# Two attention layers of a graph network: the weighted sum of the values moves from three VectorE additions to TensorE's accumulation in PSUM

## The chip, the cores and the metric

The kernel runs on one core of a Trainium2 chip. Its engines have short names in the profile: PE is TensorE (PEld its weight loads), DVE is VectorE, ACT is ScalarE, POOL is GpSimd, SP is SyncE. The metric is the device time of one execution in microseconds (us).

## The reference

Four graph layers run in sequence over 3125 nodes of 256 features and 53125 edges, sorted by destination. The change touches the two middle layers, which are attentions over each node's incoming edges. The first of them (4 heads, hd = 64) computes

```python
mod_k = K[src] + 0.2 * rel[:, None, :]
scores = jnp.einsum('ehd,ehd->eh', Q[dst], mod_k) / D ** 0.5
ex = jnp.exp(scores - seg_max[dst])
w = ex / segment_sum(ex, dst)[dst]
agg = segment_sum(w[:, :, None] * V[src], dst)
```

The second (8 heads, hd = 32) does the same with `key_j = k[src] + edge_attr @ We`, and takes its softmax over all edges together.

## The kernel before

`attend(nc, S, A, layer)` runs each of these two layers. Nodes stand in 25 blocks of 128, one node for each partition, ordered by degree. The work goes in steps: one step takes one block of 128 nodes and four incoming edges of each (QE = 4 rows). In this run a layer has 120 steps, in 15 turns of a loop of AQ = 8 steps. The softmax is a running one: `S["m"]` holds the highest score of a node so far, `S["l"]` the sum of the weights, and `S["big"][:, b, D:D2]` the weighted sum of the values; each step rescales the old sum and adds its four rows.

The engines work on each step k as follows.

- **SP** loads the step's record `rec` (node numbers, masks, block number) into one of RING = 8 slots (L1577), once the slot's last step has been used up (`s_done`).
- **POOL** gathers, by indirect DMA, the key and value rows of four neighbours into `ring[k]` (L1618; each row has 256 key and 256 value features). In layer 2 it also gathers the edge features (L1595). In the first ROW_TURNS = 12 turns of layer 1, POOL also scatters the sorted edge features that layer 2 will need, five scatters in a turn (L781). SP loads what these need (L768 to L770) at the start of the turn, after the scatters of the last turn have landed, and only then the records of the new turn.
- **ACT** makes the one-hot rows of the edge types in layer 1, four steps ahead (L1646, L1649), copies the turned features (L1638), and at the step's end takes the exponential of the scores (L1664), which writes the weights `w` to PSUM.
- **PE** forms the keys in PSUM `psX`, two buffers: edge part (L1688), the turning of later features (L1675), and the gathered key rows, added by a product with the identity (L1693).
- **DVE** multiplies the keys by the query (`prod`, L1764), reduces to scores (L1770), masks, takes the maximum (L1782) and subtracts it (L1786). Between these it works on the values of the step before: it weights the four value rows into `terms` (L1708), adds rows 2 and 3 to 0 and 1 (L1712), rescales the old sum into PSUM `so_far` (L1715), and adds the last two rows, the second time back to `S["big"]` (both L1719).

An engine's instructions run in the order in which they are written; semaphores order the engines. `Chain` is DVE's own counter: `put` counts an instruction, `until` waits for one. `hold` is a wait followed by an empty instruction. `block_of` reads the step's block number from `rec` into a register.

## Time and profile before

| | |
|---|---|
| median of 3 executions | 4426.8 us (4426.5 to 4433.76) |
| the profiled execution | 4430.44 us, its span 4428.7 us |
| busy over the span | DVE 3251.2 us (73%), POOL 2971.0 (67%), PE 2703.4 (61%), PEld 1441.3, ACT 719.2 (16%) |
| mean granted TensorE clock | 0.784 of full speed |
| layer 1's steps (`attend`, layer 1) | from about 1822 to 2604 us of the span |
| layer 2's steps (`attend`, layer 2) | from about 2839 to 3626 us of the span |

The two layers that the change touches take 35% of the span. Busy time is an average over stages with other limits, and a busy PE isn't one at its peak: at half clock the same products show as twice the busy time. Where an engine waits, a row names what ended the wait.

### The profile page before, as it was taken

To read this page: it belongs to the slowest core of one execution; us is meant where nothing else is said; L and a number is where in the kernel's file an instruction comes from. 1 tells how busy PE (TensorE), PEld (TensorE's weight loads), DVE (VectorE), ACT (ScalarE), POOL (GpSimd) and SP (SyncE) were. 2 spreads that over 40 slices of the span, in tenths; PEclk is the share of its full clock that TensorE was granted. 3 is DMA by queue.
4 is the path that set the end of the run, shared out by engine and by line. 5 is a ranking of instruction groups with operands and counts; after the bars stand their busy time and mean duration, and the time that the engine had idled before them with its cause. 6 is when DMAs were issued, how large, how long until landed. Compare 5 with 4: busy or idle time off the path is not lost. (4 is left out here: it accounts for less than half of the span.)

```text
span 4428.7 us, 52906 instructions
## 1 busy us (share of the span) xinstructions
PE 2703.4 (61%) x11454; PEld 1441.3 (33%) x11454; DVE 3251.2 (73%) x7572; ACT 719.2 (16%) x2122; POOL 2971.0 (67%) x2929
## 2 busy tenths in 40 slices
PE   4244578888887799566666657588888853000007
PEld 4144332222222688233333334344444432000004
DVE  7497458888888233498999976489998986666664
ACT  0011110000000233233333321111111102000004
POOL 0477667776666577677777737677777745777772
PEclk8555799999999899777787878778888866555558
DMA  3235346666665333466666633366666643444441
GB/s 159 36 113 152 78 122 178 178 175 173 173 173 153 73 61 63 114 173 171 173 171 176 200 70 71 99 188 187 188 185 187 186 111 78 111 108 108 108 106 40
DMA packets 408930, 594.52 MB, mean 134 GB/s; under 512 B 267146, under 2 KB 273430, under 8 KB 407806
## 3 DMA queue, kind: packets, MB, share of 16 engines
q0 software_dynamic: 185552, 519.27, 42.5%
q1 hardware_dynamic: 223278, 74.01, 7.1%
q8 instruction: 51, 0.84, 0.1%
q14 instruction: 49, 0.40, 0.0%
HBM read 532.97 MB, written 59.26 MB: 134 GB/s over the span
## 5 line engine op out<-in xcount | busy, mean ns | idle before, releaser
L1106 POOL DMA_INDIRECT edge_ring<-tab,edge_rec x480 | 469.6, 978 | 146.2 <-issue 136.2
L1688 PE MATMUL edge_psX<-edge_w_edge,edge_featT 64*128 64x256 f32 x1920 | 446.7, 456 | 194.1 <-DVE edge_prod L1764 191.4
L2028 POOL DMA_INDIRECT state<-tab,edge_rec x480 | 453.8, 945 | 155.4 <-issue 145.9
L1693 PE MATMUL edge_psX<-state,ident 128*128 128x512 f32 x720 | 451.8, 761 | 101.5 <-DMA state<-tab,edge_feat 92.1
L1135 PE MATMUL edge_psX<-state,ident 128*128 x720 | 380.0, 638 | 139.7 <-DVE edge_ring L1163 139.6
L1618 POOL DMA_INDIRECT state<-tab,edge_rec x360 | 351.8, 977 | 159.9 <-issue 103.3
L1688 PEld LDWEIGHTS edge_psX<-edge_w_edge,edge_featT 64*128 64x128 f32 x1920 | 301.4, 219 | 467.8 <-issue 407.3
L1618 POOL DMA_INDIRECT state<-tab,edge_feat x360 | 349.1, 970 | 109.7 <-issue 104.8
L2201 PE MATMUL gate_psA<-ident,gate_w_nat 128*128 128x128 f32 x8 | 2.0, 428 | 631.8 <-DMA gate_w_nat<-in_L_gnn_W_ih 631.8
L1163 DVE TENSOR_TENSOR edge_ring<-edge_psX,edge_ring 128x1024 f32<-128x1024 f32 x240 | 293.8, 1224 | 74.1 <-PE edge_psX L1142 44.1
L781 POOL DMA_INDIRECT sorted_d<-update_row_out,update_row_idx x200 | 237.2, 1186 | 91.8 <-issue 59.7
L1764 DVE TENSOR_TENSOR edge_prod<-edge_psX,state 128x1024 f32<-128x1024 f32 x240 | 294.0, 1225 | 0.0
L1770 DVE TENSOR_REDUCE edge_cat<-edge_prod 128x16 f32<-128x1024 f32 (+1 forms) x240 | 290.6, 1211 | 0.0
L1142 PE MATMUL edge_psX<-edge_w_edge,edge_featT 64*128 64x512 f32 x960 | 273.6, 647 | 0.0
L1693 PEld LDWEIGHTS edge_psX<-state,ident 128*128 128x128 f32 x720 | 155.2, 239 | 242.3 <-issue 121.9
L1135 PEld LDWEIGHTS edge_psX<-state,ident 128*128 128x128 f32 x720 | 118.9, 191 | 325.8 <-DVE edge_ring L1163 168.6
L1664 ACT ACTIVATE edge_psW<-edge_cat 128x20 f32<-128x20 f32 (+1 forms) x240 | 47.6, 198 | 1085.8 <-DVE edge_cat L1786 1085.8
L1675 PE MATMUL edge_psT<-ident,edge_feat 128*64 128x128 f32 (+1 forms) x732 | 151.0, 322 | 116.2 <-ACT edge_feat L1649 93.6
L1708 DVE TENSOR_TENSOR edge_terms<-state,edge_psW 128x1024 f32<-128x1024 f32 x180 | 218.3, 1213 | 0.0
L2201 PEld LDWEIGHTS gate_psA<-ident,gate_w_nat 128*128 128x128 f32 x8 | 1.6, 224 | 632.2 <-DMA gate_w_nat<-in_L_gnn_W_ih 632.2
L532 POOL DMA_INDIRECT state<-in_edge_sr,rank_edge_i x128 | 156.2, 1220 | 50.6 <-issue 44.7
L1103 POOL DMA_INDIRECT edge_feat<-in_edge_attr,edge_rec x120 | 118.2, 985 | 92.8 <-DMA edge_rec<-rec_d 69.3
(439 smaller groups left out, 6360.9 us busy)
## 6 DMA issues: line engine op xcount, KB each, us to landing
sorted_d<-state SPq DMA_DIRECT2D x7, 2380.0 KB
state<-src_rows SPq DMA_DIRECT2D x25, 562.5 KB
state<-low_rows SPq DMA_DIRECT2D x25, 562.5 KB
state<-tab,edge_rec POOLq DMA_INDIRECT x840, 3.0
edge_ring<-tab,edge_rec POOLq DMA_INDIRECT x600, 3.7
update_row_out<-in_edge_attr SPq DMA_DIRECT2D x40, 156.2 KB
edge_rec<-rec_d SPq DMA_DIRECT2D x364, 8.0 KB, 3.0
state<-tab,edge_feat POOLq DMA_INDIRECT x360
```

The lines of the kernel that those rows point to most:

```text
L781: pool.indirect_dma_start(out=self.S["sorted_d"][:, :], out_offset=bass.IndirectOffsetOnAxis(ap=self.idx[:, k, j:j + 1], axis=0), in_=self ...
L1106: pool.indirect_dma_start(out=ring[:, k, s, :], out_offset=None, in_=S["tab0"][:, :], in_offset=bass.IndirectOffsetOnAxis(ap=rec[:, k, R_S ...
L1135: pe.matmul(psX[:, 2 * h + i, :], S["ident"][:, :], blk(S["big2"], b), start=True, stop=False)
L1142: last = pe.matmul(psX[:, 2 * h + i, :], featT[lo:lo + ED, k % 2, h, :], w_edge[lo:lo + ED, :], start=(h == 1 and i == 1), stop=True)
L1163: dve.tensor_tensor(both, psX[:, 2 * h:2 * h + 2, :], both, ALU.add).then_inc(s_xr, 1)
L1618: pool.indirect_dma_start(out=ring[k][:, s, :], out_offset=None, in_=S[f"tab{layer}"][:, :], in_offset=node_of(k, s)).then_inc(s_g[k], 16)
L1688: pe.matmul(psX[k % 2][:, s % 2, s // 2, :], featT[lo:lo + ED, k % 4, s // PAIR, :], w_edge[lo:lo + ED, :], start=(s < 2), stop=False, ski ...
L1693: last = pe.matmul(psX[k % 2][:, a, :, :], S["ident"][:, :], ring[k % RING].rearrange("p (c a) f -> p a c f", a=2)[:, a, :, 0:D], start=Fa ...
L1708: return dve.tensor_tensor(terms[:, :, :].rearrange("p s (h d) -> p s h d", h=heads), vals, bc(w[:, 0:QE, :], 3, [P, QE, heads, hd]), ALU. ...
L1764: dve.tensor_tensor(prod[:, :, :].rearrange("p (c a) d -> p a c d", a=2), psX[k % 2][:, :, :, :], blk(S["big"], b)[:, 0:D].unsqueeze(1).un ...
L1770: scored = step.put(dve.tensor_reduce(score[:, 0:QE, :].rearrange("p s h -> p (s h)"), prod[:, :, :].rearrange("p s (h d) -> p (s h) d", d ...
L2028: pool.indirect_dma_start(out=ring[:, k, s, :], out_offset=None, in_=S["tab3"][:, :], in_offset=bass.IndirectOffsetOnAxis(ap=rec[:, k, R_S ...
```

## The change

The buffer `terms` and the additions `halve` and `add_half` are gone. `weigh` writes the weighted values back into the ring, in place, and counts `s_terms`. `decay` still writes the rescaled old sum to PSUM. Then PE adds the four weighted rows onto that with four products with the identity (`add_terms`, 256 columns each), and ACT copies the finished sum from PSUM to `S["big"]` (`write_sum`, counts `s_acc`). For that ACT now reads the block number itself in each step. A slot's record is loaded when `s_acc` says that its last step's sum was written. On DVE the weighing and the rescaling now stand ahead of the step's product, behind the wait for the exponential of the step before.

```diff
@@ -1544,7 +1544,6 @@
...
-        terms = ph.sb("terms", [P, QE, D])
...
@@ -1573,7 +1572,7 @@
...
                 def load(t, q, at):
                     k = q % RING
-                    sp.wait_ge(s_done[k], uses(t, q, RING))
+                    sp.wait_ge(s_acc, t * AQ + (q + 2))
...
@@ -1648,7 +1647,19 @@
...
+                def block_of(q, t=None):
+                    k = q % RING
+                    if t is not None:
+                        hold(act, s_rec[k], uses(t, q, RING) * 16)
+                    return act.value_load(rec[0:1, k, BLOCK:BLOCK + 1], min_val=0, max_val=NB - 1)
+
+                def write_sum(t, k, b):
+                    hold(act, s_sum, t * AQ + (k + 1))
+                    act.activation(blk(S["big"], b)[:, D:D2], so_far, ACT.Copy).then_inc(s_acc, 1)
+
                 act.nop().then_inc(s_exp, 1)
+                act.nop().then_inc(s_acc, RING)
+                act.wait_ge(s_wr, 1)
                 n = turns(act)
                 if layer == 1:
                     for q in range(AHEAD):
@@ -1656,12 +1667,17 @@
                 for k in range(TURNED):
                     copy_features(0, k)
                 with nc.Fori(0, n, engines=[act.engine], hint_back_edge=True) as t:
+                    b = block_of(RING - 1)
                     for k in range(AQ):
                         copy_features(t, k + TURNED)
                         if layer == 1:
                             one_hots(t, k + AHEAD)
+                        write_sum(t, k, b)
+                        if k < AQ - 1:
+                            b = block_of(k, t)
                         act.wait_ge(s_cat, t * AQ + (k + 1))
                         act.activation(w, cat[:, k % 2, :, :], ACT.Exp).then_inc(s_exp, 1)
+                write_sum(n, 0, block_of(RING - 1))
...
@@ -1675,7 +1691,14 @@
...
+                def add_terms(t, k, at):
+                    pe.wait_ge(s_terms, t * (2 * AQ) + (2 * k + 2))
+                    for s in range(QE):
+                        last = pe.matmul(so_far, S["ident"][:, :], ring[at][:, s, D:D2], start=False, stop=(s == QE - 1), skip_group_check=True)
+                    last.then_inc(s_sum, 1)
+
                 pe.wait_ge(s_wr, 1)
+                pe.matmul(so_far, S["ident"][:, :], w_edge[:, :], start=True, stop=True).then_inc(s_open, 1)
...
@@ -1694,6 +1717,8 @@
...
                         last.then_inc(s_x, 1)
+                        add_terms(t, k, (k - 1) % RING)
+                add_terms(n, 0, RING - 1)
...
@@ -1705,34 +1730,14 @@
...
                 def weigh(at):
                     vals = ring[at][:, :, D:D2].rearrange("p s (h d) -> p s h d", h=heads)
-                    return dve.tensor_tensor(terms[:, :, :].rearrange("p s (h d) -> p s h d", h=heads), vals,
-                                             bc(w[:, 0:QE, :], 3, [P, QE, heads, hd]), ALU.mult)
-
-                def halve():
-                    return dve.tensor_tensor(terms[:, 0:2, :], terms[:, 0:2, :], terms[:, 2:4, :], ALU.add)
-
-                def decay(acc):
-                    return dve.tensor_tensor(so_far.rearrange("p (h d) -> p h d", h=heads), acc.rearrange("p (h d) -> p h d", h=heads),
-                                             bc(w[:, QE, :], 2, [P, heads, hd]), ALU.mult)
-
-                def add_half(to, i):
-                    return dve.tensor_tensor(to, so_far, terms[:, i, :], ALU.add)
-
-                def last_values(step, t, k, at, b):
-
-                    dve.wait_ge(s_exp, t * AQ + (k + 1))
+                    dve.tensor_tensor(vals, vals, bc(w[:, 0:QE, :], 3, [P, QE, heads, hd]), ALU.mult).then_inc(s_terms, 1)
+
+                def decay(t, k, b):
+                    dve.wait_ge(s_acc, t * AQ + (k + RING))
+                    dve.nop(nofuse=True)
                     acc = blk(S["big"], b)[:, D:D2]
...
-                    dve.nop().then_inc(s_done[at], 1)
+                    dve.tensor_tensor(so_far.rearrange("p (h d) -> p h d", h=heads), acc.rearrange("p (h d) -> p h d", h=heads),
+                                      bc(w[:, QE, :], 2, [P, heads, hd]), ALU.mult).then_inc(s_terms, 1)
...
                 dve.nop().then_inc(s_wr, 1)
                 dve.nop().then_inc(s_xr, 2)
-                for k in range(RING - 1):
-                    dve.nop().then_inc(s_done[k], 1)
+                dve.wait_ge(s_open, 1)
                 n = turns(dve)
                 with nc.Fori(0, n, engines=[dve.engine], hint_back_edge=True) as t:
...
@@ -1755,44 +1759,43 @@
...
-                        at = (k - 1) % RING
                         mask = rec[:, k % RING, R_MASK:R_MASK + QE].bitcast(F32) if layer == 1 else feat[:, k % RING, :, ED + 1]
-                        score, m = cat[:, k % 2, :, :], blk(S["m"], b)[:, 0:heads]
-                        acc, l = blk(S["big"], b_prev)[:, D:D2], blk(S["l"], b_prev)[:, 0:heads]
+                        score, m, l = cat[:, k % 2, :, :], blk(S["m"], b)[:, 0:heads], blk(S["l"], b_prev)[:, 0:heads]
+                        step.put(dve.tensor_scalar(score[:, QE, :], m, 0.0, None, ALU.add))
+                        hold(dve, s_exp, t * AQ + (k + 1))
+                        weigh((k - 1) % RING)
+                        decay(t, k, b_prev)
                         dve.wait_ge(s_x, t * AQ + (k + 1))
-                        step.put(dve.tensor_scalar(score[:, QE, :], m, 0.0, None, ALU.add))
                         dve.tensor_tensor(prod[:, :, :].rearrange("p (c a) d -> p a c d", a=2), psX[k % 2][:, :, :, :],
                                           blk(S["big"], b)[:, 0:D].unsqueeze(1).unsqueeze(1).broadcast_to([P, 2, QE // 2, D]), ALU.mult).then_inc(s_xr, 1)
-                        hold(dve, s_exp, t * AQ + (k + 1))
                         step.put(dve.tensor_tensor(l, l, w[:, QE, :], ALU.mult))
-                        weighted = step.put(weigh(at))
+                        b_next = block_of(k + 1, t) if k < AQ - 1 else None
                         dve.wait_ge(s_xr, t * AQ + (k + 3))
                         scored = step.put(dve.tensor_reduce(score[:, 0:QE, :].rearrange("p s h -> p (s h)"),
                                                             prod[:, :, :].rearrange("p s (h d) -> p (s h) d", d=hd), AX.X, ALU.add))
-                        b_next = block_of(k + 1, t) if k < AQ - 1 else None
-                        step.put(dve.tensor_reduce(tot[:, :], w[:, 0:QE, :].rearrange("p r h -> p h r"), AX.X, ALU.add))
-                        step.until(weighted)
-                        halved = step.put(halve())
-                        dve.nop().then_inc(s_done[at], 1)
+                        summed = step.put(dve.tensor_reduce(tot[:, :], w[:, 0:QE, :].rearrange("p r h -> p h r"), AX.X, ALU.add))
                         step.until(scored)
                         masked = step.put(dve.tensor_tensor(score[:, 0:QE, :], score[:, 0:QE, :], bc(mask, 2, [P, QE, heads]), ALU.add))
-                        decayed = step.put(decay(acc))
+                        step.until(summed)
+                        step.put(dve.tensor_tensor(l, l, tot[:, :], ALU.add))
                         step.until(masked)
                         dve.nop(nofuse=True)
-                        highest = step.put(dve.tensor_reduce(m, score.rearrange("p r h -> p h r"), AX.X, ALU.max))
-                        step.until(decayed)
-                        summed = step.put(add_half(so_far, 0))
-                        step.until(highest)
+                        step(dve.tensor_reduce(m, score.rearrange("p r h -> p h r"), AX.X, ALU.max))
                         dve.tensor_tensor(score, score, bc(m, 1, [P, ROWS, heads]), ALU.subtract).then_inc(s_cat, 1)
-                        step.put(dve.tensor_tensor(l, l, tot[:, :], ALU.add))
-                        step.until(summed)
-                        step(add_half(acc, 1))
                         b_prev, b = b, b_next
...
                 step = Chain(dve, s_v, n * CH + PRE)
-                last_values(step, n, 0, RING - 1, block_of(RING - 1))
+                b = block_of(RING - 1)
+                l = blk(S["l"], b)[:, 0:heads]
+                hold(dve, s_exp, n * AQ + 1)
+                weigh(RING - 1)
+                decay(n, 0, b)
+                step(dve.tensor_tensor(l, l, w[:, QE, :], ALU.mult))
+                step(dve.tensor_reduce(tot[:, :], w[:, 0:QE, :].rearrange("p r h -> p h r"), AX.X, ALU.add))
+                step(dve.tensor_tensor(l, l, tot[:, :], ALU.add))
+                dve.nop(nofuse=True)
         ph.close()
```

VectorE, the beginning of a step inside a turn of layer 1, before: `edge_prod` is the product with the query, `edge_terms` the weighted values.

```order
L1763 ISA
L1763 TENSOR_SCALAR edge_cat<-m 128x4
L1764 ISA
L1764 TENSOR_TENSOR edge_prod<-edge_psX,state 128x2x2x256
L1767 REGISTER_ALU
L1767 TENSOR_TENSOR l<-l,edge_psW 128x4
L1708 TENSOR_TENSOR edge_terms<-state,edge_psW 128x1024
```

The same place now (`state` stands for the ring's slots that lie in it, as well as for the sums and queries):

```order
L1764 ISA
L1764 TENSOR_SCALAR edge_cat<-m 128x4
L862 REGISTER_ALU
L1733 TENSOR_TENSOR state<-state,edge_psW 128x4x256
L1736 REGISTER_ALU
L1739 ISA
L1739 TENSOR_TENSOR edge_psS<-state,edge_psW 128x256
L1769 ISA
L1769 TENSOR_TENSOR edge_prod<-edge_psX,state 128x2x2x256
L1771 REGISTER_ALU
L1771 TENSOR_TENSOR l<-l,edge_psW 128x4
L1729 TENSOR_LOAD edge_rec
```

The weighing (L1708, now L1733) and the rescaling (L1739) moved ahead of the product, and the register load (L1729) now stands ahead of the reduction instead of behind it.

ScalarE, one step inside a turn of layer 1, before:

```order
L1638 ACTIVATE edge_featT<-edge_psT 128x256
L1646 ACTIVATE edge_away<-iota_c,edge_rec 128x64 x4
L1648 REGISTER_ALU
L1649 ACTIVATE edge_feat<-edge_away,ones 128x256
L1664 ACTIVATE edge_psW<-edge_cat 128x20
```

And now:

```order
L1637 ACTIVATE edge_featT<-edge_psT 128x256
L1645 ACTIVATE edge_away<-iota_c,edge_rec 128x64 x4
L1647 REGISTER_ALU
L1648 ACTIVATE edge_feat<-edge_away,ones 128x256
L1658 ISA
L1658 ACTIVATE state<-edge_psS 128x256
L1654 TENSOR_LOAD edge_rec
L1654 ISA x2
L1679 ACTIVATE edge_psW<-edge_cat 128x20
```

The writing of the sum and a register load now stand between the one-hot rows and the exponential, on an engine that keeps this order.

TensorE, one step inside a turn of layer 1, now (before, the row of L1697 and the one ahead of it are absent):

```order
L1707 REGISTER_ALU
L1711 MATMUL edge_psX<-edge_w_edge,edge_featT 128x256 x4
L1691 MATMUL edge_psT<-ident,edge_feat 128x128 x2
L1716 MATMUL edge_psX<-state,ident 128x512 x2
L1695 REGISTER_ALU
L1697 MATMUL edge_psS<-state,ident 128x256 x4
```

Four products of 256 columns are added at the end of the step, between its gathered keys and the next step's edge part.

## Rows read from the trace of the kernel before

**Rows 1.** Three stretches; columns: length, busy (count) by engine, PEclk, DMA share, GB/s

```profile
640.00:1420.00 780.00, 642.62 (x1820) 204.19 (x1818) 673.54 (x798) 43.70 (x114) 560.50 (x574) 0.99 0.62 175
1860.00:2580.00 720.00, 465.97 (x1584) 224.27 (x1585) 647.50 (x1572) 238.79 (x803) 512.49 (x511) 0.80 0.63 173
2860.00:3600.00 740.00, 622.15 (x1864) 331.68 (x1862) 674.14 (x1624) 102.24 (x246) 562.98 (x582) 0.83 0.67 187
```

**Rows 2.** POOL's first wait, 2900 to 3590 (total, times, longest); L1618's landing

```profile
POOL state L1618 <- issue: 96.3, 316, 0.3
...
DMA to landing us min/median/max: 3.3/3.8/6.3
```

**Rows 3.** Timeline around one turn's end in layer 1: start us, duration us

```profile
2218.31 1.20 POOL L781 DMA_INDIRECT sorted_d<-edge_row_out,edge_row_idx  x1 [0.30 <-issue]
...
2232.02 0.94 POOL L1618 DMA_INDIRECT state<-tab,edge_rec  x1 [2.23 <-DMA edge_rec<-rec_d]
...
2232.87 0.17 ACT L1664 ACTIVATE edge_psW<-edge_cat 128x20 f32<-128x20 f32 x1
...
2233.22 0.16 DVE L1767 TENSOR_TENSOR l<-l,edge_psW 128x4 f32 x1 [1.36 <-ACT edge_psW L1664]
```

**Rows 4.** Timeline of one step of layer 1

```profile
2212.96 1.23 DVE L1764 TENSOR_TENSOR edge_prod<-edge_psX,state 128x1024 f32<-128x1024 f32 x1
...
2214.16 1.22 DVE L1708 TENSOR_TENSOR edge_terms<-state,edge_psW 128x1024 f32<-128x1024 f32 x1
...
2214.33 1.14 PE L1688 MATMUL edge_psX<-edge_w_edge,edge_featT 64*128 64x256 f32 x8 [2.67 <-DVE edge_prod L1764]
...
2215.29 1.21 DVE L1770 TENSOR_REDUCE edge_cat<-edge_prod 128x16 f32<-128x1024 f32 x1
...
2215.67 1.88 PE L1693 MATMUL edge_psX<-state,ident 128*128 128x512 f32 x4
...
2217.19 0.42 DVE L1715 TENSOR_TENSOR edge_psS<-state,edge_psW 128x256 f32<-128x256 f32 x1
...
2217.99 0.17 DVE L1786 TENSOR_TENSOR edge_cat<-edge_cat,m 128x20 f32<-128x20 f32 x1
...
2218.19 0.19 ACT L1664 ACTIVATE edge_psW<-edge_cat 128x20 f32<-128x20 f32 x1 [3.91 <-DVE edge_cat L1786]
2218.31 0.37 ACT L1638 ACTIVATE edge_featT<-edge_psT 128x256 f32<-128x256 f32 x1
...
2218.85 1.23 DVE L1764 TENSOR_TENSOR edge_prod<-edge_psX,state 128x1024 f32<-128x1024 f32 x1
```

**Rows 5.** DVE's timeline: a turn's start and the loop's end, layer 1

```profile
2552.43 0.17 DVE L1763 TENSOR_SCALAR edge_cat<-m 128x4 f32 x1 [2.11 <-issue]
...
2600.61 0.16 DVE L1727 TENSOR_TENSOR l<-l,edge_psW 128x4 f32 x1 [1.08 <-issue]
```

**Rows 6.** PE's timeline near layer 2's start: the same place one step apart

```profile
2856.33 0.63 PE L1675 MATMUL edge_psT<-ident,edge_feat 128*64 128x128 f32 x4
...
2860.67 0.63 PE L1675 MATMUL edge_psT<-ident,edge_feat 128*64 128x128 f32 x4
```

**Rows 7.** Timeline of layer 2's first DMAs

```profile
2832.09 1.16 SPq L1570 DMA_DIRECT2D edge_w_edge<-in_L_gnn_We  x2
...
2836.86 32.91 SPq L1577 DMA_DIRECT2D edge_rec<-rec_d  x10
2839.36 0.98 POOL L1595 DMA_INDIRECT edge_feat<-sorted_d,edge_rec  x1 [14.17 <-DMA edge_rec<-rec_d]
```

**Rows 8.** Timeline of layer 2's end

```profile
3604.51 0.95 POOL L1618 DMA_INDIRECT edge_ring<-tab,edge_feat  x1 [0.30 <-issue]
...
3606.93 3.78 PE L1688 MATMUL edge_psX<-edge_w_edge,edge_featT 64*128 64x256 f32 x8
...
3615.47 1.23 DVE L1764 TENSOR_TENSOR edge_prod<-edge_psX,state 128x1024 f32<-128x1024 f32 x1
...
3625.26 0.42 DVE L1719 TENSOR_TENSOR state<-edge_psS,edge_terms 128x256 f32 x1
```

More of the change, by code:

```diff
@@ L1554, in attend @@
         psX = [ph.ps(f"psX{i}", [P, 2, QE // 2, D]) for i in range(2)]
-        s_rec, s_done, s_feat, s_g = ([ph.sem(f"{n}{k}") for k in range(RING)] for n in (
-            "rec_loaded", "quad_done", "feat_ready", "rows_loaded"))
-        s_w, s_v, s_T, s_fT, s_x, s_xr, s_cat, s_exp, s_wr, s_away = (ph.sem(n) for n in (
+        s_rec, s_feat, s_g = ([ph.sem(f"{n}{k}") for k in range(RING)] for n in ("rec_loaded", "feat_ready", "rows_loaded"))
+        s_w, s_v, s_T, s_fT, s_x, s_xr, s_cat, s_exp, s_wr, s_away, s_open, s_terms, s_acc, s_sum = (ph.sem(n) for n in (
             "weights_loaded", "dve_step", "feat_turned", "featT_ready", "keys_ready", "keys_read",
-            "scores_ready", "weights_ready", "w_edge_ready", "types_compared"))
+            "scores_ready", "weights_ready", "w_edge_ready", "types_compared",
+            "sums_open", "terms_ready", "sum_written", "sum_ready"))
         turns = lambda eng: eng.value_load(S[f"turns{layer - 1}"][0:1, 0:1], min_val=TURNS_MIN, max_val=NG_PAD // AQ)
-        CH = 12 * AQ
+        CH = 7 * AQ
         FEAT_INC = 1 if layer == 1 else 16
```

10 lines of the change are left out of this document (removed).

## The prediction

> **What bounds the kernel now.** I read the page first (which engines are busy, and when), then the windows by stage, then the waits of each stage, then the timeline of single steps. The page alone misleads: it shows DVE as the busiest engine, and the change takes work off DVE, but the question is what each of the two layers waits for.
>
> Layer 1, the 12 turns with scatters. POOL gathers four rows a step and scatters five more groups a turn. SP loads the next turn's records only after the scatters have landed, so POOL, which starts the fifth scatter at 2218.31, starts the next turn at 2232.02, after 2.23 us of waiting for records [rows 3]. This loop holds POOL and SP alone, and a shorter DVE step doesn't shorten it. Up to the fifth scatter a turn has 24 gathers and four scatters, which at 0.94 + 0.3 and 1.20 + 0.3 make 36 us; with the 13.7 from 2218.31 to 2232.02 a turn takes about 50.
>
> Layer 1, the last three turns. There are no scatters, and DVE holds the steps: one product starts 5.89 us after the last (2212.96 to 2218.85) [rows 4]. At a turn's start DVE loses another 2.11 us [rows 5].
>
> Layer 2. POOL issues five DMAs a step, and its longest wait is 0.3 us [rows 2]: it works without a pause. From the first issue at 2839.36 [rows 7] to the last at 3604.51 [rows 8] it takes 765 us for 120 steps, 6.38 us a step. DVE, with the step of above, and PE wait for it.
>
> So only the end of layer 1 and the two ends of layer 2 can gain. Elsewhere the change must not push another engine over POOL's pace.
>
> **DVE's new step**, in the order in which the change writes it, from [rows 4]. From the product's start to the reduction 1.23, and 0.05 for the hand-over (the reduction now follows the product directly; between the subtraction's end, 2218.16, and the exponential that waits for it the row shows 0.03). Reduction 1.21 + 0.05. The mask and the maximum are as small as the subtraction: 0.17 + 0.05 each. From the subtraction's start (2217.99) to the exponential's (2218.19) 0.20, the exponential 0.19, and from its end to DVE's next instruction 0.18 (2233.04 to 2233.22) [rows 3]. Weighing 1.13 (2214.16 to 2215.29), rescaling 0.42. Sum: 1.28 + 1.26 + 0.22 + 0.22 + 0.57 + 1.13 + 0.42 = 5.10 us. The three additions are gone, but the round trip to ACT (0.57), which the last addition and the product used to hide, now stands on DVE's path.
>
> **PE's new step.** Four products of 256 columns against the identity. The trace doesn't show this shape, but the gather of keys sends the same number of columns through the same weights in 1.88 us [rows 4]; that is the price at full clock. At half clock eight passes of 256 took 3.78 us [rows 8]. In layer 1 a step of PE is then 1.34 (edge part and turning, 2214.33 to 2215.67) + 1.88 + 1.88 = 5.10. In layer 2, from one turning to the next, all old work takes 4.34 [rows 6], and with the addition 6.22. That is under POOL's 6.38, by little.
>
> DVE's and PE's sides of a step now start together: the addition waits for the rescaling, and the next step's keys stand behind the addition in PE's queue. In layer 1 each side needs 5.10, and below that a step can't go. If ACT's writing of the sum (0.37 for 128x256 from PSUM [rows 4]) and its register load (at most 1.08, as DVE's at the loop's end [rows 5]) come late, it can reach the old 5.9. I take 5.4, nearer to the lower bound: the addition ends 2.0 after the product's start, the writing at 2.4, the register load at 3.5, and the scores are ready at 3.2 (1.28 + 1.26 + 0.44 + 0.17), so the exponential is 0.3 late.
>
> **The sum.** Layer 1: the stop for late records falls on a turn's sixth step, for the last time in the eleventh turn; from there DVE runs free, over 2 + 8 + 23 steps to the last product. Gain 33 x (5.89 - 5.40) = 16.2 us. Against that, the restart after the stop is dearer. From the stopped exponential to the next step's product it took 4.7 (5.89 less 1.20 from product to weighing); now weighing, rescaling and a whole step stand there, 1.55 + 5.4: 2.2 more. Ahead of the exponential the writing and the register load stand in ACT's queue, 1.5; and the first addition runs at half clock, 1.9. Together 5.6. Inside the 12 turns this has cover: restart to product 5, seven steps 37.8, the turn's boundary 1.8 (2.11 + 0.3 less the round trip), scores 3.2, in all 47.8 of 50. Net -10.6.
>
> Layer 1's last sum: before, from the last product's start to the last addition's end 10.2 us (3615.47 to 3625.68 in layer 2 [rows 8], the same code). Now 3.2 to the scores, 1.08 at the loop's end, 1.55, the addition 2.0, the writing 0.5: 8.3. Gain 1.9.
>
> Layer 2's beginning: the first records were issued at 2836.86, released by DVE after its memsets; SP's loads of the weights were done by 2833.25 [rows 7]. Now ACT releases them at once, and only SP's register load (about 1.08) stands between: 2834.4. POOL starts some 2.4 us earlier; I take 2.0.
>
> Layer 2's end: the last gather is issued at 3604.51, the last product starts at 3615.47, with PE at half clock [rows 8]. Now, with a landing of 3.8 [rows 2] and a gather of 1.9, it can start at 3610.2: gain 5.3, and 1.9 more behind it. But PE, at 6.22 plus a wait of about 0.9 a turn for DVE's boundary, has only 0.05 us a step to spare, so some lag remains at the end; I take off 2.5. Together -4.7.
>
> Sum: -10.6 - 1.9 - 2.0 - 4.7 = -19.2 us. On the profiled execution's own 4430.44 us this gives 4411.2. That execution lies 3.6 us over the median of the three runs, so for the median 4426.8 - 19.2 = 4408, rounded. About 0.2% (8.9 us) is what a measurement of this kernel can tell from no change. Bounds of the open costs: with a step of 5.10 (9.9 more) and no lag of PE (2.5 more) 4395; with a step of 5.9 (16.2 less) and no gain at layer 2's end 4429.
>
> **TensorE's clock** decides whether PE's prices hold. In the two layers PE was granted 0.80 and 0.83 on average; in the edge stage ahead of them 0.99, with PE busy 642.62 of 780 us [rows 1]. In an attention step PE stands 2.67 us for the product [rows 4]. After the change it has some 0.2 us of idle time in a step, so I expect the 2.4 GHz level almost throughout. The Trainium skill, "TensorE: Matmul & The Clock Gate", section "HAM oscillation — how this bites in real kernels", speaks against cheap products here: where short bursts alternate with waits, the clock falls in the waits and each burst starts at 1.2 GHz. By that rule alone the addition would cost 3.78 each time and the sum would be that of rival 2. The trace agrees where PE waited long, as at layer 2's end.
>
> **The rivals.**
> (1) A register load takes the place of the additions: ACT's delays the exponential, or DVE's own, now ahead of the reduction, delays that. Fully on the path it gives a step of 5.10 + 1.08 = 6.2, in layer 1 33 x 0.3 = +10, the restart 5.6, less 1.9, 2.0 and up to 4.7: +7 to +12, about 4436. With half of it on the path (5.65) the end is at -6 to -11, about 4418. For it: both loads stand ahead of what is waited for. Against it: before, a load stood between two instructions of DVE that kept their pace.
> (2) PE becomes the bound of layer 2, and the kernel slower. Its place is the addition between a step's gather and the next edge part; it decides when PE's mean step passes 6.38. At half clock the step is twice 6.22, 12.4, so 5% of the time at that level is enough. With 17%, half of what the trace shows now, the rate is 0.83/6.22 + 0.17/12.4, a step of 6.80: 120 x 0.42 = +50, less what layer 1 still gains: about 4470. For it: a margin of only 0.16 us. Against it: the clock was lost where PE waited, and the change fills the waits.
> (3) POOL paces the end of layer 1 too, and less than half of the 16 us comes: about 4420, within 0.2%. For it: five of its DMAs in a step are as dear as DVE's new step is. Against it: there are only four there, 5.0 us.
>
> **Chances.** My forecast (4395 to 4417) 0.56. Rivals (1) and (3) 0.24: 0.03 of it faster, 0.16 within 0.2%, 0.05 slower. Rival (2) 0.20: 0.03 within 0.2%, 0.17 slower. So faster 0.59, same 0.19, slower 0.22. The range 4394 to 4440 leaves out most of (2) and little else.
>
> **What would show it.** DVE's products 5.3 to 5.5 us apart in layer 1's last three turns (with (1) about 6); the turns with scatters as long as before; POOL in layer 2 still without waits beyond 0.3 us, and 2 us earlier at its start (with (2) it would wait for records); PEclk in both layers 0.93 or more; the addition 1.9 us from its first to its last product. The forecast is wrong if PE's step in layer 2 is over 6.4, or if idle time shows ahead of the exponential or the reduction.

## The result and the profile after

| | before | changed |
|---|---|---|
| median | 4428.62 us (6 runs) | 4381.88 us (6 runs, 4377.9 to 4386.0) |
| ratio, 95% interval | | 0.9892 (0.988 to 0.9905) |
| profiled execution, its span | 4430.44, 4428.7 us | 4381.48, 4379.6 us |

The change takes 47 us off. The forecast was 19 us (4408), with a range down to 4394: the direction was right, the size was not, and half of the gain came from a place that the forecast had fixed.

First the busy times of the changed kernel's span, by engine.

```profile
PE 2941.5 (67%) x13394; PEld 1721.9 (39%) x13394; DVE 3023.2 (69%) x6846; ACT 824.2 (19%) x2364; POOL 2943.4 (67%) x2929
```

DVE lost 228 us of work and PE gained 238, in the directions that the diff gives. POOL is the one to look at: its instructions are the same as before, and yet it is busy 27.6 us less.

The three stretches of [rows 1], changed kernel (length, busy and count by engine, PEclk, DMA share, GB/s; the last one ends 40 us earlier, since the layer ends 49 us earlier):

```profile
640.00:1420.00 780.00, 642.98 (x1822) 204.22 (x1820) 673.57 (x798) 43.30 (x113) 561.32 (x574) 0.99 0.62 175
1860.00:2580.00 720.00, 612.34 (x2528) 361.74 (x2528) 555.33 (x1272) 293.47 (x942) 498.73 (x512) 0.94 0.62 173
2860.00:3560.00 700.00, 677.97 (x2685) 445.16 (x2684) 547.51 (x1232) 150.23 (x350) 529.38 (x561) 1.00 0.68 190
```

The granted clock rose to 0.94 and 1.00 in the two layers. The next rows are from the changed kernel's timeline (start, duration): the eleventh turn's last scatter and the first gather of the next turn [rows 3], three products of layer 1's last steps [rows 4], layer 2's first DMAs [rows 7] and its end [rows 8].

```profile
2359.58 1.20 POOL L781 DMA_INDIRECT sorted_d<-edge_row_out,edge_row_idx  x1 [0.30 <-issue]
...
2373.68 0.95 POOL L1617 DMA_INDIRECT state<-tab,edge_rec  x1 [2.86 <-DMA edge_rec<-rec_d]
...
2556.51 1.23 DVE L1769 TENSOR_TENSOR edge_prod<-edge_psX,state 128x1024 f32<-128x1024 f32 x1 [0.38 <-PE edge_psX L1716]
...
2561.51 1.22 DVE L1769 TENSOR_TENSOR edge_prod<-edge_psX,state 128x1024 f32<-128x1024 f32 x1
...
2566.97 1.23 DVE L1769 TENSOR_TENSOR edge_prod<-edge_psX,state 128x1024 f32<-128x1024 f32 x1 [0.38 <-PE edge_psX L1716]
...
2802.53 1.16 SPq L1569 DMA_DIRECT2D edge_w_edge<-in_L_gnn_We  x2
...
2805.23 3.96 SPq L1576 DMA_DIRECT2D edge_rec<-rec_d  x7
...
2807.77 0.99 POOL L1594 DMA_INDIRECT edge_feat<-sorted_d,edge_rec  x1 [12.14 <-DMA edge_rec<-rec_d]
...
3559.25 0.95 POOL L1617 DMA_INDIRECT edge_ring<-tab,edge_feat  x1 [0.30 <-issue]
...
3566.96 1.22 DVE L1769 TENSOR_TENSOR edge_prod<-edge_psX,state 128x1024 f32<-128x1024 f32 x1 [1.33 <-PE edge_psX L1716]
...
3575.83 0.38 ACT L1658 ACTIVATE state<-edge_psS 128x256 f32 x1 [5.36 <-PE edge_psS L1697]
```

Laid beside the trace of before, the two profiled executions differ by 49.1 us, and they fall in these places:

| place | forecast | measured |
|---|---|---|
| POOL's loop in layer 1's turns with scatters, up to the last stop for records (2385.01 before, 2373.68 after) | 0 | -11.3 |
| restart after that stop, up to a product of DVE (2396.88 before, 2389.74 after) | +5.6 | +4.2 |
| DVE's 32 free steps, from that product to the last (2593.93 before, 2566.97 after) | -16.2 | -19.8 |
| layer 1's last sum | -1.9 | -1.0 |
| layer 2's beginning | -2.0 | -3.6 (2.1 of it from SP's records, 1.5 ahead of the layer) |
| POOL in layer 2, first to last issue: 765.2 before, 3559.25 - 2807.77 = 751.5 after | 0 | -13.7 |
| layer 2's end, last issue to the end: 21.2 before, 3575.83 + 0.38 - 3559.25 = 17.0 after | -4.7 | -4.2 |

The terms come to 49.4; the rest of the program gave 0.3 back. Two terms that the forecast set to nothing hold 25 of the 49 us, and both are POOL's. The groups of POOL's gathers into the six ring slots that lie in `state`, layer 1 and layer 2 (count, busy us, mean ns, idle time before), of the kernel before:

```profile
L1618 POOL DMA_INDIRECT state<-tab,edge_rec x360 | 351.8, 977 | 159.9 <-issue 103.3 <-DMA edge_rec<-rec_d 56.6
L1618 POOL DMA_INDIRECT state<-tab,edge_feat x360 | 349.1, 970 | 109.7 <-issue 104.8 <-DMA edge_rec<-rec_d 3.7 <-DMA edge_feat<-sorted_d,edge_rec 1.2
```

and of the changed kernel:

```profile
L1617 POOL DMA_INDIRECT state<-tab,edge_rec x360 | 341.9, 950 | 155.7 <-issue 100.9 <-DMA edge_rec<-rec_d 54.8
L1617 POOL DMA_INDIRECT state<-tab,edge_feat x360 | 340.4, 946 | 109.7 <-issue 106.3 <-DMA edge_rec<-rec_d 1.8 <-DMA edge_feat<-sorted_d,edge_rec 1.5
```

The mean fell by 24 to 27 ns, but the usual gather did not become shorter. In layer 2 of the kernel before, 562 of POOL's 602 DMA instructions took 0.94 to 0.99 us, and 40 took 1.06 to 1.46. Here is one of the 40 with its neighbours, from POOL's timeline of the kernel before:

```profile
3213.87 0.95 POOL L1618 DMA_INDIRECT state<-tab,edge_feat  x1 [0.30 <-issue]
3215.12 1.38 POOL L1618 DMA_INDIRECT state<-tab,edge_feat  x1 [0.30 <-issue]
3216.80 0.95 POOL L1595 DMA_INDIRECT edge_feat<-sorted_d,edge_rec  x1 [0.30 <-DMA edge_rec<-rec_d]
```

and what DVE did then:

```profile
3213.78 1.21 DVE L1770 TENSOR_REDUCE edge_cat<-edge_prod 128x32 f32<-128x1024 f32 x1
3214.91 0.18 DVE L1773 TENSOR_REDUCE edge_tot<-edge_psW 128x8 f32<-128x32 f32 x1
3215.00 0.68 DVE L1712 TENSOR_TENSOR edge_terms<-edge_terms 128x512 f32<-128x512 f32 x1
```

L1712 is `halve`, the addition of two of the four weighted rows onto the other two, with both inputs and the output in SBUF. The long gather begins 0.12 us after its start. Each of the 40 long instructions begins 0.04 to 0.43 us after the start of a halving, and the later it begins, the less it is long (0.04: 1.46, 0.12: 1.38, 0.25: 1.25, 0.43: 1.06): it is held until some 0.55 us of the halving's 0.68 are over. A gather that is already under way when a halving begins keeps its 0.95 us. Together the 40 are 13.3 us longer than usual ones, and POOL's layer 2 became 13.7 us shorter. In the changed kernel there is no halving, and none of the 602 is over 0.99 us.

### The profile page after: what moved, and what is told of

Same layout as the page of the kernel before. It is cut to its first block and busy times, and to the rows that moved or that the text cites. A ratio compares the mean times of both kernels' runs of the same rounds, so it can differ in the third digit from the quotient of the medians.

```text
span 4379.6 us, 57465 instructions
## 1 busy us (share of the span) xinstructions
PE 2941.5 (67%) x13394; PEld 1721.9 (39%) x13394; DVE 3023.2 (69%) x6846; ACT 824.2 (19%) x2364; POOL 2943.4 (67%) x2929
## 5 line engine op out<-in xcount | busy, mean ns | idle before, releaser
L2031 POOL DMA_INDIRECT state<-tab,edge_rec x480 | 453.8, 945 | 154.8 <-issue 145.9
L1617 POOL DMA_INDIRECT state<-tab,edge_rec x360 | 341.9, 950 | 155.7 <-issue 100.9
L1697 PE MATMUL edge_psS<-state,ident 128*128 128x256 f32 x1440 | 367.5, 400 | 72.1 <-DVE edge_psS L1739 72.1
L1711 PE MATMUL edge_psX<-edge_w_edge,edge_featT 64*128 64x256 f32 x1920 | 383.0, 404 | 2.6 <-ACT edge_featT L1637 2.6
L1697 PEld LDWEIGHTS edge_psS<-state,ident 128*128 128x128 f32 x1440 | 279.5, 199 | 212.7 <-DVE edge_psS L1739 151.7
L1716 PE MATMUL edge_psX<-state,ident 128*128 128x512 f32 x720 | 347.2, 605 | 12.0 <-DMA state<-tab,edge_feat 8.5
L1711 PEld LDWEIGHTS edge_psX<-edge_w_edge,edge_featT 64*128 64x128 f32 x1920 | 257.8, 191 | 113.5 <-issue 80.6
L1733 DVE TENSOR_TENSOR state<-state,edge_psW 128x1024 f32<-128x1024 f32 x180 | 219.7, 1221 | 119.3 <-ACT edge_psW L1679 118.1
L1135 PEld LDWEIGHTS edge_psX<-state,ident 128*128 128x128 f32 x720 | 119.0, 191 | 326.0 <-DVE edge_ring L1163 168.7
L1658 ACT ACTIVATE state<-edge_psS 128x256 f32 x242 | 92.5, 382 | 622.5 <-PE edge_psS L1697 622.5
L1118 ACT ACTIVATE edge_featT<-edge_psT 128x256 f32<-128x256 f32 x120 | 46.0, 383 | 792.3 <-PE edge_psT L1131 792.3
L532 POOL DMA_INDIRECT state<-in_edge_sr,rank_edge_i x128 | 155.8, 1217 | 50.4 <-issue 44.5
```

Source lines behind the costliest of these rows:

```text
L1135: pe.matmul(psX[:, 2 * h + i, :], S["ident"][:, :], blk(S["big2"], b), start=True, stop=False)
L1617: pool.indirect_dma_start(out=ring[k][:, s, :], out_offset=None, in_=S[f"tab{layer}"][:, :], in_offset=node_of(k, s)).then_inc(s_g[k], 16)
L1697: last = pe.matmul(so_far, S["ident"][:, :], ring[at][:, s, D:D2], start=False, stop=(s == QE - 1), skip_group_check=True)
L1711: pe.matmul(psX[k % 2][:, s % 2, s // 2, :], featT[lo:lo + ED, k % 4, s // PAIR, :], w_edge[lo:lo + ED, :], start=(s < 2), stop=False, ski ...
L1716: last = pe.matmul(psX[k % 2][:, a, :, :], S["ident"][:, :], ring[k % RING].rearrange("p (c a) f -> p a c f", a=2)[:, a, :, 0:D], start=Fa ...
L2031: pool.indirect_dma_start(out=ring[:, k, s, :], out_offset=None, in_=S["tab3"][:, :], in_offset=bass.IndirectOffsetOnAxis(ap=rec[:, k, R_S ...
```

## The experiments

**Theory A**: a POOL issue that begins while DVE works on two inputs in SBUF is held up, so the removed halving had slowed POOL, and that is the missing half of the gain. **Theory B**: POOL's long issues come from DVE's load as a whole, or don't matter, and the gain is that of DVE's shorter step alone.

**1. The halving alone.** In the kernel before, only the halving's second input is exchanged.

```diff
-                    return dve.tensor_tensor(terms[:, 0:2, :], terms[:, 0:2, :], terms[:, 2:4, :], ALU.add)
+                    first = terms[:, 0:2, :].rearrange("p s (h d) -> p s h d", h=heads)
+                    return dve.tensor_tensor(first, first, bc(w[:, 0:2, :], 3, [P, 2, heads, hd]), ALU.add)
```

> The kernel before, with one instruction exchanged: the addition that halves the four weighted rows (128x512, both inputs and the output in SBUF) becomes an addition of the same size and place whose second input is the weights in PSUM. The sums thereby miss two of four rows; DVE's step, PE and POOL's issues are as before. Theory A (the SBUF-only addition holds up POOL's issues that begin while it runs): no POOL gather in either layer over 1.0 us, POOL's stretch of layer 2 from 765 to about 752 us, the turns with scatters 0.9 us shorter each, in all some 22 to 26 us less than the kernel before (0.994 to 0.995). Theory B (POOL's issues were long because of DVE's load as a whole, or the time was gained by the shorter DVE step): nothing changes, gathers of up to 1.4 us stay, within 0.2% of the kernel before.

Measured: 4402.08 against 4425.86 us, 0.9943 (0.9929 to 0.9957). The exchanged instruction takes 677 ns on average, the halving took 681. No gather of the two layers is over 0.99 us, and POOL's layer 2, from first to last issue, is 751.5 us. From its timeline, first POOL, then DVE, around the start of one such addition:

```profile
3220.01 0.94 POOL L1595 DMA_INDIRECT edge_feat<-sorted_d,edge_rec  x1 [0.30 <-issue]
3221.25 0.95 POOL L1618 DMA_INDIRECT edge_ring<-tab,edge_feat  x1 [0.30 <-issue]
```

```profile
3219.90 0.68 DVE L1713 TENSOR_TENSOR edge_terms<-edge_terms,edge_psW 128x512 f32<-128x512 f32 x1
```

The issue at 3220.01 begins 0.11 us into the addition, as in the pair above, and takes 0.94. The scatters of layer 1 take 578.9 us from first to last, against 589.9 before. One operand in PSUM instead of SBUF gives half of the whole change's gain, with the lengths and the order of DVE's instructions and PE's work untouched. Theory B is refuted by this. The exchanged operand also differs in form (one weight is read for many features); that this is not the cause is shown by experiment 5, where an operand of this form in SBUF holds POOL up.

**2. The halving put back, and its control.** To the changed kernel an addition is put behind each weighing, once with both inputs in SBUF, once with the weights in PSUM as the second.

```diff
                         weigh((k - 1) % RING)
+                        step.put(dve.tensor_tensor(extra[:, 0:2, :], extra[:, 2:4, :], extra[:, 2:4, :], ALU.add))
                         decay(t, k, b_prev)
```

> The changed kernel with one addition more in each step, 128x512, inputs and output in SBUF, in buffers that nothing else reads, behind the weighing. DVE's step gets some 0.62 us longer, which in layer 1's free steps costs about 34 x 0.62 = 21 us by every theory; in layer 2 PE's step of 5.92 us should cover it. Theory A: gathers of up to 1.4 us are back in both layers, POOL's layer 2 is about 764 us again and layer 1's turns with scatters lose 11 us: in all 21 + 13 + 11 = 45 us over the changed kernel, about 4427. Theory B with DVE's load as the cause: the same time as the kernel with the extra instruction that reads PSUM.

> The control to the run with the extra SBUF addition: the same place, size and buffers, but the second input is the weights in PSUM. Theory A: no gather over 1.0 us, POOL's layer 2 at 752 us, turns with scatters as in the changed kernel; only the 21 us of layer 1's free steps are lost, about 4403. Theory B: the same as the run with the SBUF addition, gathers of up to 1.4 us.

Measured: 0.9946 (0.9932 to 0.996) with SBUF and 0.9952 (0.9939 to 0.9966) with PSUM. The lengths do as theory A says: 35 gathers of layer 1 and 23 issues of layer 2 are over 1.04 us again with the SBUF addition, all begun inside it, and none with the other. But the times can't be told apart, where 24 us were expected. The control shows a part of the reason: with 0.6 us more on DVE, layer 2's steps alternate between 5.93 and 6.25 us and a turn of eight takes some 50.4 us, just above the 50.1 that POOL needs (751.5 / 15). So DVE and PE now set part of that layer. In the two profiled executions POOL's layer 2 takes 761.0 us with SBUF and 753.2 with PSUM, and from its first issue to DVE's last product 768.7 and 763.6: of 7.8 us, 5.1 come out. Their spans differ by 13.4 us, but the one with SBUF was the slowest of its five runs, and the medians differ by 0.7. As a price of the held-up issues this pair is inconclusive.

**3. The layers apart.** Each layer changed alone, the other with the code of before (the edit only calls the old function for one layer).

> Layer 1 as changed, layer 2 as before. Theory A (POOL's issues no longer held up, and DVE's shorter step in the free turns): about 11 us from POOL in the turns with scatters, 16 from DVE's free steps, 1 from the last sum, in all 28 us less than the kernel before, gathers in layer 2 still up to 1.4 us. The prediction's own view, with POOL's pace fixed: 12.5 us less.

> Layer 2 as changed, layer 1 as before. Theory A: 13.7 us from POOL's issues, 4.2 from the end, 2.1 from the beginning, 20 us less than the kernel before. The prediction's own view, with POOL's pace fixed: 6.7 us less. If the gains of the two layers are not independent, this and the run with layer 1 alone will not add up to 47 us.

Measured: 0.9943 (0.9929 to 0.9956) with layer 1 alone, 25 us less by the ratio; 0.9961 (0.9948 to 0.9975) with layer 2 alone, 17 us less. Together some 42 of the 47. With layer 1 alone layer 2 still has 40 issues over 1.04 us and layer 1 none; with layer 2 alone it is the other way round. The prediction's own view (12.5 us, 0.9972, and 6.7 us, 0.9985) lies outside both intervals, theory A's inside.

**4. PE's addition cut to a quarter.**

```diff
-                    for s in range(QE):
+                    for s in range(QE - 1, QE):
                         last = pe.matmul(so_far, S["ident"][:, :], ring[at][:, s, D:D2], ...
```

> The changed kernel, but PE adds only the last of the four weighted rows, so three are missing from the sums: 0.5 us of PE's time in a step instead of 1.9, and 1.4 us more in which it waits. If the granted clock rose because the addition fills PE's waits, it falls back in layer 1 from 0.94 towards the 0.80 of before, and in layer 2 from 1.00 towards 0.83 to 0.9. The time: layer 2 stays with POOL, 751 us; in layer 1's free turns the steps that took 5.46 where their neighbours took 5.00 go to 5.0 if PE was what they waited for (7 us less, about 4375), and stay if it was ScalarE (about 4382).

Measured: 0.9875 (0.986 to 0.989), not to be told from the changed kernel's 0.9892. Windows of this kernel in layer 1 and layer 2, columns as above:

```profile
1860.00:2560.00 700.00, 482.63 (x1825) 235.75 (x1826) 543.26 (x1252) 288.47 (x932) 500.57 (x512) 0.89 0.65 178
2850.00:3560.00 710.00, 602.02 (x2035) 334.56 (x2035) 550.47 (x1244) 144.99 (x354) 535.65 (x566) 0.93 0.69 190
```

The clock falls from 0.94 and 1.00 to 0.89 and 0.93: part of its rise came from the addition, which fills PE's waits. The rest of the rise over [rows 1] stays, though PE is busy hardly longer than before: 482.6 us busy in 700 here, 466.0 in 720 there. And nearly all of layer 1's free steps within a turn now take 4.98 us. The 5.46 us of every second step in the changed kernel were PE's side, whose four products, edge part, turning and gather take 5.0 us without a gap; DVE's side alone is 4.98.

**5. The suspected cost made larger.** In the changed kernel the weights go to SBUF instead of PSUM. Everything else stays.

```diff
-        w = psW[:, 0:ROWS * heads].rearrange("p (r h) -> p r h", h=heads)
+        w = ph.sb("w", [P, ROWS, heads])[:, :, :]
```

> The changed kernel, with the exponentials written to SBUF instead of PSUM; nothing else differs, and everything is still computed. With this the weighing (1.21 us) and the rescaling (0.42) have both inputs in SBUF, as the removed halving (0.68) had. Theory A: POOL's issues that begin while they run take up to 2 us; at one such issue a step with 0.4 to 0.5 us each, 50 to 60 us in layer 2 and 40 to 50 in the turns with scatters, in all 60 to 100 us over the changed kernel and so slower than the kernel before (4440 to 4480); at the least 20 us over the changed kernel. Theory B: DVE's instructions as long as before, no gather over 1.0 us, the same time as the changed kernel (4382).

Measured: 4468.53 against 4432.6 us, 1.0084 (1.0071 to 1.0098): slower than the kernel before, and some 85 us slower than the changed kernel. POOL's layer 2 takes 806.8 us instead of 751.5, and from the first to the last scatter of layer 1 it takes 611.8 instead of 578.4. POOL's timeline of this kernel, three issues, and DVE's weighing:

```profile
3197.03 0.94 POOL L1594 DMA_INDIRECT edge_feat<-sorted_d,edge_rec  x1 [0.30 <-issue]
3198.28 1.93 POOL L1617 DMA_INDIRECT state<-tab,edge_feat  x1 [0.30 <-issue]
3200.51 0.94 POOL L1617 DMA_INDIRECT state<-tab,edge_feat  x1 [0.30 <-issue]
```

```profile
3198.16 1.22 DVE L1733 TENSOR_TENSOR state<-state,edge_w 128x1024 f32<-128x1024 f32 x1 [0.19 <-ACT edge_w L1679]
```

The weighing is as long as in the changed kernel (1226 ns, against 1221), but the issue that begins in it takes twice its time. In layer 2 of this kernel the issues that begin 0.06, 0.52 and 1.01 us into a weighing take 1.98, 1.53 and 1.03 us: each is held until 1.1 of the weighing's 1.22 us are over, as with the halving. So the cost hardly shows on DVE's rows; it shows on POOL's, and grows with the length of the DVE instruction.

**6. The beginning of the layers.** The first records are released after DVE's preparations, as before the change.

```diff
-                act.nop().then_inc(s_acc, RING)
                 act.wait_ge(s_wr, 1)
+                act.nop().then_inc(s_acc, RING)
```

> The changed kernel, with the first records of each layer released only after DVE's preparations, as in the kernel before. It measures the term of the beginning alone: the first record's issue in layer 2 comes 4.8 us after the load of the weights instead of 2.7, and the end is 2 us later (up to 3 with layer 1's own beginning); the rest as in the changed kernel. If something else in the beginning paced POOL, its first issue doesn't move.

Measured: the records are issued 5.08 us after the load of the weights (2811.34 - 2806.26) instead of 2.70, and POOL's first issue in layer 2 comes 7.69 us after that load instead of 5.24: the term is 2.4 us, near the 2.0 of the forecast. The ratio, 0.9911 (0.9895 to 0.9926), is too coarse for it; its centre lies 8 us over the changed kernel. The two profiled spans differ by 8.6 us: 2.4 are this term, 3.5 lie in layer 1's turns with scatters, whose length varies from run to run (below), and most of the rest comes after layer 2's last issue.

**7. The same thing in another stage.** The first edge stage also has a DVE addition with both inputs in SBUF (L1161, the own row added to the fourth edge), and 50 gathers over 1.04 us. On top of the changed kernel, ScalarE puts the own row into PSUM and PE's edge product is added onto it.

```diff
                         for q in range(AQ):
...
+                        b = block_of(act, t, q)
+                        act.wait_ge(s_xr, t * (2 * AQ) + (2 * q + 2))
+                        act.activation(psX[:, QE - 1, :], blk(S["big2"], b), ACT.Copy).then_inc(s_own, 1)
...
-                            if h == 1:
-                                step(dve.tensor_tensor(ring[:, k, QE - 1, :], ring[:, k, QE - 1, :], blk(S["big2"], b), ALU.add))
```

> The same suspicion carried to the first edge stage, on top of the changed kernel: there the addition of the own row to the fourth edge (128x512, all SBUF) goes from DVE to ScalarE, which copies the own row into PSUM, where PE's edge product is added onto it. Theory A: the 50 gathers of that stage that took up to 1.36 us go back to 0.95, 18 us of POOL's time in 813; DVE's chain in the step is 0.7 us shorter too. Since POOL there waits 67 us for records, which wait for DVE, DVE's chain is the bound at times: 15 to 40 us faster than the changed kernel. Theory B for the gathers: they stay long, and only DVE's chain counts.

Measured: 4313.07 against 4425.86 us, 0.9748 (0.9734 to 0.9761): 64 us better than the changed kernel, where 15 to 40 were expected. The next run keeps an addition of this size on DVE, but one with an input from PSUM (the running sum times zero, so the own row is left out).

```diff
-                                step(dve.tensor_tensor(ring[:, k, QE - 1, :], ring[:, k, QE - 1, :], blk(S["big2"], b), ALU.add))
+                                step(dve.scalar_tensor_tensor(ring[:, k, QE - 1, :], psS[:, :], 0.0, ring[:, k, QE - 1, :], ALU.mult, ALU.add))
```

> The changed kernel; in the first edge stage the addition of the own row to the fourth edge stays on DVE, at the same place and size, but its second input is the running sum in PSUM, multiplied by zero, so the own row is missing from one edge in four. It tells apart the two things that the move to ScalarE did at once. If the held-up gathers cost the time there: gathers of 0.95 us and most of the 68 us that the move gave. If it was DVE's chain, shorter by one instruction: gathers of 0.95 us too, but at most the 18 us that they were stretched, and rather 5 to 10, since POOL waits for records there.

Measured: 0.987 (0.9855 to 0.9885), by its centre 10 us under the changed kernel, as expected, though the two intervals overlap. In the profiled executions POOL's stretch of this stage went from 812.9 to 801.8 us. The held-up gathers don't explain that: 44 are still long, by 14.9 us in all against 18.4, and now all of them begin in the first addition of a step (L1170), whose running sum still lies in SBUF. DVE's idle time ahead of the exchanged instruction does (count, busy us, mean ns, idle us; changed kernel, then this one):

```profile
L1161 DVE TENSOR_TENSOR edge_ring<-edge_ring,state 128x512 f32<-128x512 f32 x120 | 83.2, 693 | 27.8 <-DVE edge_psS L1170 27.8
```

```profile
L1161 DVE SCALAR_TENSOR_TENSOR edge_ring<-edge_psS,edge_ring 128x512 f32<-128x512 f32 x120 | 83.0, 691 | 15.9
```

So in this stage DVE's chain sets the pace. In the ten kernels that leave the stage as it was, its long gathers are 17 to 27 us longer than usual ones in all, and POOL's stretch is 811.8 to 814.0 us whichever it is: what the held-up gathers cost here isn't seen. POOL waits for records less in the kernel with ScalarE; the rows are POOL's longest wait for records in that stage, of the changed kernel and then of the kernel with ScalarE (total us, times, longest):

```profile
POOL edge_feat L1103 <- DMA edge_rec<-rec_d: 67.1, 43, 11.6
```

```profile
POOL edge_feat L1103 <- DMA edge_rec<-rec_d: 11.7, 2, 11.4
```

A last run lets ScalarE copy the running sum into PSUM too.

```diff
+                        act.wait_ge(s_v, t * CH + QE * q)
+                        act.activation(psS[:, :], blk(S["big"], b), ACT.Copy).then_inc(s_open, 1)
```

> On top of the kernel whose own row goes through ScalarE in the first edge stage: ScalarE also copies the running sum of the next block into PSUM, so that the first of the four additions there, the last one with both inputs in SBUF (22 gathers of up to 1.46 us, 7.1 us in all), reads PSUM. Theory A: no gather of that stage over 1.0 us, POOL's stretch there 750 instead of 755 us, 5 to 7 us faster than that kernel (4307). If the copy comes late and DVE waits for it, the same or slower.

Measured: no gather of that stage over 1.0 us, and POOL's stretch there 748.8 us instead of 756.4, as expected; the time is 0.9747 (0.9733 to 0.976), the same as without. The profiled execution lost the 7.6 us again in layer 1, where the twelve turns with scatters took 584.1 us from first to last scatter instead of 574.9.

This bears on the 11.3 us of the table above. In the nine kernels whose layer 1 has no DVE addition of this size with both inputs in SBUF, that stretch takes 574.9 to 584.1 us, 580.1 on average; in the two with the halving 589.9 and 587.2, and with the SBUF addition of experiment 2 581.5, inside the range of the nine. The stretch has two parts. From a turn's first gather to its fifth scatter POOL issues, and over the last eleven of these turns that sums to 397.8 to 398.8 us in the nine kernels, 406.9 and 407.0 with the halving, and 404.1 with the SBUF addition. From the fifth scatter to the next turn's first gather POOL ends by waiting for records; that part sums to anything from 150 to 160 us, and doesn't follow the DVE additions. So the held-up issues are worth some 9 of the 11.3 us, and the rest is of the kind that varies between executions.

## Why the prediction was wrong

**The step that failed** is POOL's pace taken as fixed: in layer 2 POOL "works without a pause" at "6.38 us a step", and of the turns with scatters "a shorter DVE step doesn't shorten it". Both terms stood at 0 in the sum and measured 13.7 and 11.3 us. That POOL doesn't pause in layer 2 is right: it doesn't wait, before or after. But I took its pace for POOL's own. It was not: it contained 40 issues held up by DVE's halving, and the change removes that halving. Experiment 1 removes nothing else and gives 24 us; what the whole change gains beyond that, 0.9892 against 0.9943 or some 22 us, is near the 19.2 that the forecast added up from the other terms (24.4 in the table). The page before could have shown it: 600 issues of 0.95 + 0.30 us are 750 us, not 765, and the group's mean of 970 ns stood over the usual 950 of its own rows. The turns with scatters showed the same: the prediction's own sum of issues up to the fifth scatter is 36 us, and before the change this part took 37.0 on average (406.9 / 11), after it 36.2. I divided a stretch by its steps and did not ask which instructions made up the rest.

A rule that bears on it is in the Trainium skill, "SBUF — State Buffer", section "Who interferes with whom": a DVE instruction with two SBUF inputs contends with a GpSimd instruction that reads SBUF. The trace agrees, with 0.95 us against up to 1.46 (halving) and 1.99 (weighing in experiment 5), if a gather's issue counts as such an instruction; its offsets lie in SBUF, but no run here tries it without. The same section infers that a `tensor_tensor` leaves the writing of a DMA's descriptors alone, and by that the gathers would have kept their length; here the measurement decides, and they did not. How much there was to gain stood in the rows: the 13.3 us of the long issues in layer 2.

**DVE's new step**: forecast 5.4 us, bounds 5.10 and 5.9. It is 4.99 and 5.46 in turns, 5.22 on average, and the turn's boundary step fell from 7.87 to 6.67. The free steps gain 19.8 instead of 16.2. The round trip to ACT stands on DVE's path as the working says, but in these steps not ACT's writing or register load, from which the working took its 5.4: the second level, 5.46, is PE's 5.0 us side falling behind and catching up, as experiment 4 shows. That 5.4 lies near 5.22 is in part luck. PE's step in layer 2 is 5.93 us, not 6.22.

**The restart** costs 4.2 instead of 5.6, the **last sum** gains 1.0 instead of 1.9, **layer 2's end** 4.2 instead of 4.7, its **beginning** 2.1 instead of 2.0 (2.4 in experiment 6; the further 1.5 us ahead of the layer is not explained). These terms have their right signs and places. Without the 1.5 us their errors nearly cancel; with it and the free steps, the terms outside POOL's pace gained 24.4 instead of 19.2.

**The rivals.** (1) and (2) do not occur in the usual step: the exponential starts 0.03 us after DVE's subtraction, the reduction follows the product by 1.25 us, PE is granted 0.94 and 1.00, and its addition takes 1.89 us in layer 2 and 1.99 in layer 1, near the 1.88 that was taken from the gather. But both occur together after PE has waited. In 14 of layer 1's 121 additions the time is 3.1 to 3.8 us: after each of the eleven stops for records, as the restart's term has it, at the very end, and at two turn starts of the free steps. The rows show one of these two, from the changed kernel's timeline:

```profile
2440.02 3.68 PE L1697 MATMUL edge_psS<-edge_ring,ident 128*128 128x256 f32 x8 [1.97 <-DVE edge_psS L1739]
...
2443.89 0.38 ACT L1658 ACTIVATE state<-edge_psS 128x256 f32 x1 [3.27 <-PE edge_psS L1697]
...
2444.51 0.19 ACT L1679 ACTIVATE edge_psW<-edge_cat 128x20 f32<-128x20 f32 x1 [0.24 <-issue]
```

The addition runs at the 1.2 GHz level (granted clock 0.50 there), ACT's writing and register load come behind it, and the exponential starts 1.45 us after the subtraction. That step took 7.14 us, the other one 7.09, where the remaining two turns have 5.46 and the kernel before 5.98. So some 3.3 us were lost to the order that rival (1) names and the price that rival (2) names, which the forecast's sum had only at the restart. The prediction's sentence on bursts that alternate with waits thus came true in part: PE's addition fell to that level after waits of 1.97 and 1.99 us, and kept to the 2.4 GHz level after 2.00 and 1.52 in the two other turns and after the 0.3 us of every second usual step; what decides between them is not shown. In the section of the Trainium skill that it draws on, "TensorE: Matmul & The Clock Gate", "HAM oscillation — how this bites in real kernels", the waits are longer than the bursts between them. (3) does not occur in layer 1's last turns, whose steps are at PE's and DVE's pace. **What I had no rival for** was a gain on an engine that the change doesn't touch.

## What to carry to other kernels

Where POOL issues indirect DMAs all the time, look at the spread of their lengths, not at their mean: a few issues of 1.4 us among many of 0.95 point to a DVE instruction that runs when they begin, and DVE's own rows show nothing. If that instruction has both inputs in SBUF, put one of them in PSUM, or give the work to another engine; that one operand was worth 24 us here, and the weights moved the wrong way cost 85. But first see whether POOL or DVE's chain sets the stage: in the first edge stage taking an instruction off DVE gave 64 us, and taking the last held-up gathers away gave nothing that the run's time shows.

## What the runs showed of the hardware

Whether an issue is held depends on where the DVE instruction's inputs lie: at 128x512 in the same place, 681 ns with both in SBUF holds POOL's issue, 677 ns with one in PSUM does not. How long it is held depends on the instruction's length (experiment 5). A `scalar_tensor_tensor` with both inputs in SBUF and its output in PSUM holds too (L1170, experiment 7). DVE itself hardly waits for POOL: 235 of 242 halvings took 0.68 us, the longest 0.74.

How often the two meet depends on how the steps of DVE and the issues of POOL fall against each other: 40 times in 120 steps of layer 2 with the halving, 23 with the added instruction behind the weighing. In the first edge stage the long gathers that begin in L1170 rose from 6 to 44 when L1161 no longer held any.
